# Cross attention in two pairs of items: context keys and values made in the stage ahead, scores on 32 lanes

## The chip, the cores and the metric

The kernel runs on one core of a Trainium2 chip, in one launch. The metric is the device time of that launch in microseconds, as the median of the runs.

## The reference, cut to what matters

Two decoder layers act on x of 16 batches x 256 tokens x 128 channels, with a context of 16 x 64 tokens x 96 channels. Each layer has an attention, a cross attention to the context and a feed-forward part; a layer norm without gain follows each of the six:

```
x = layernorm(x + linear_attention(x))
x = layernorm(x + cross_attention(x, ctx) + bo)
x = layernorm(x + gated_experts(x))
x = layernorm(x + self_attention(x))
x = layernorm(x + cross_attention(layernorm(x)*g+b, layernorm(ctx)*gi+bi))
x = layernorm(x + heads_and_experts(x))
```

Cross attention has 8 heads of 16 channels and 64 keys: q = x Wq, k = ctx Wk, v = ctx Wv, softmax(q k^T / 4) v, then Wo. All of it is float32.

## The kernel before

**Rounds and items.** Two rounds each take 8 batches, as 4 items of 2 batches (512 tokens, 4 tiles of 128). The six stages of a round run in order; within one, each engine goes through its own written list, and semaphores join the lists. `X(it)` and `Y(it)` are the two PSUM banks of item `it`, `XY(it)` both. SBUF tiles of a stage lie in the `arena`, one quarter an item, and the stages' tiles share its words.

**Cross attention before** (`c` is 0 for the first, 1 for the second; `s` the stage's number, 1 and 4). For each item TensorE turns the tokens (`transpose4`, L492), ScalarE copies them (`x_xT`), TensorE makes keys and both batches' values of the context (L575, L578) and the query (L581), ScalarE copies them (`x_kv`, `x_qT`). The keys of a batch are spread to 8 heads x 64 columns, with zeros where a channel is of another head (`x_K`): VectorE does batch 0 (L1650), GpSimd batch 1 (L2109) and the values' spread `x_V` (L2112). So scores of one tile are one matmul of 128 channels against 512 columns (L592), and one bank holds one tile with all heads. A half of an item is one batch: 2 tiles, 1,024 columns. VectorE takes the maximum over each 64 keys (L1658) and subtracts it (L1660), ScalarE takes the exponential (L1235), TensorE turns the eight squares (`turn`, L606), ScalarE copies (`keep_turned`, L1239). `values_and_sums` (L616, L620) multiplies with the values and with ones, on 32 columns of the array each; `invert` (L1246, L1248) makes 1/sum as exp(-ln), `divide` (L1665) multiplies it in, `project` (L498) applies Wo. `add_up_and_variance` adds the old x (L1568) and makes mean and variance (L1530, L1534), `rstd_of` on ScalarE the inverse deviation, `normalise_item` (L1548) the new x.

**Order before.** All lists go through items 0 to 3 for each step: turns, then keys, values and query, then the scores of batch 0 of all items, then those of batch 1 of all items. In the second half, turns of item `it + 1`, values of `it - 1` and the projection of `it - 2` alternate. The normalising of the stage follows the variances of all four items: in the first kind it stands in the experts' stage (`mean_squares`, L1556, then `scaled_tokens`), in the second kind in the stage itself, behind it `keep_keys` (L1983) of the heads stage.

**Second kind.** Its input is normalised again: `again` is the inverse deviation of the normalised x, from `mean_squares` and, on ScalarE, `made_again`; `x_xn` (L1643) is the token times it, `x_cn` (L1644) the normalised context, which TensorE turns (L566) and ScalarE scales (`x_cT`, L1220).

## Time and profile before

| | |
|---|---|
| median of 3 runs | 1634.47 us (1633.54 to 1635.11) |
| profiled execution | 1635.28 us, span 1633.2 us |
| mean granted TensorE clock | 0.922 of 2.4 GHz |
| TensorE busy | 1368.2 us, 84% |
| VectorE busy | 1240.1 us, 76% |
| ScalarE busy | 926.0 us, 57% |
| GpSimd busy | 328.8 us, 20% |

The profiled execution's own time is 2.1 us more than its span, which runs from the first to the last instruction. PE is TensorE, PEld its weight loads, DVE VectorE, ACT ScalarE, POOL GpSimd. A busy share is an average over stages, so it doesn't tell what a single stage waits for. A float32 matmul leaves two records (`x2`).

### The profile page before, as it was taken

How to read it: one execution, taken by the hardware profiler on the slowest of the kernel's cores; microseconds unless marked ns; L12 is line 12 of the kernel's file. 1: busy time of each engine (PE TensorE's matmuls, PEld its weight loads, DVE VectorE, ACT ScalarE, POOL GpSimd, SP SyncE). 2: the span in 40 equal slices, each digit the busy share in tenths (PEclk: the TensorE clock that was granted, in tenths of full speed). 3: DMA queues.
4: the chain of work that ended last, by engine and by line, in shares of the span. 5: the costliest groups of instructions: out<-in, count | busy, mean ns of one | idle time of the engine just before them, and what ended most of it. 6: DMA issues, size and time to landing. Idle time of an engine off the chain costs nothing.

```text
span 1633.2 us, 30173 instructions
## 1 busy us (share of the span) xinstructions
PE 1368.2 (84%) x11984; PEld 967.1 (59%) x11984; DVE 1240.1 (76%) x2497; ACT 926.0 (57%) x1831; POOL 328.8 (20%) x277
## 2 busy tenths in 40 slices
PE   4487899999988777998964969999999779789886
PEld 2446677777766454544444557777777565445443
DVE  0776799999885765777667679999998766667776
ACT  3544577777755354554463627777776455356543
POOL 0030453232331210000000314442424212100000
PEclk9797999999998797999986969999999888889998
DMA  9900111111100000000000001110100000000000
GB/s 300 278 26 1 39 56 37 37 40 30 31 21 1 10 1 0 2 2 1 1 26 1 1 7 52 43 46 28 46 26 25 17 1 1 1 1 2 1 1 27
DMA packets 79066, 51.84 MB, mean 32 GB/s; under 512 B 5968, under 2 KB 76521, under 8 KB 78672
## 3 DMA queue, kind: packets, MB, share of 16 engines
q1 hardware_dynamic: 74832, 41.82, 8.6%
q0 software_dynamic: 4096, 8.11, 1.8%
q8 instruction: 96, 1.57, 0.4%
q14 instruction: 42, 0.34, 0.1%
HBM read 19.20 MB, written 31.00 MB: 31 GB/s over the span
## 4 chain that ended last, share of the span: by engine, by line
PE 63%; DVE 30%; ACT 3%; issue 2%; SPq 1%; DMA 0%; DVEq 0%; ACTq 0%
PE PS L1073 8%; PE PS L804 8%; DVE arena L1857 5%; DVE xs L2001 4%; PE PS L1115 4%; PE PS L763 3%; PE PS L747 3%; PE PS L791 3%; DVE xs L1548 2%; PE PS L498 2%; DVE stats L1530 2%; PE PS L812 2%; PE PS L843 2%; DVE arena L1660 2%; DVE arena L1658 2%
## 5 line engine op out<-in xcount | busy, mean ns | idle before, releaser
L1469 ACT ACTIVATE arena<-PS 128x512 f32<-128x512 f32 x256 | 138.6, 594 | 150.1 <-PE PS L1073 150.1
L2001 DVE TENSOR_REDUCE xs<-PS 128x4 f32<-128x1024 f32 x128 | 156.0, 1224 | 73.1 <-PE PS L1062 73.1
L1073 PE MATMUL PS<-arena 32*128 32x256 f32 x1024 | 146.2, 403 | 27.4 <-DVE xs L2001 25.6
L1062 PE MATMUL PS<-arena 32*128 32x256 f32 x1024 | 143.7, 421 | 13.1 <-DVE xs L2001 10.2
L2168 POOL TENSOR_SCALAR arena<-arena 128x512 f32<-128x512 f32 x56 | 83.2, 1486 | 321.3 <-ACT arena L1332 321.3
L1073 PEld LDWEIGHTS PS<-arena 32*128 32x128 f32 x1024 | 92.8, 186 | 87.9 <-issue 83.0
L804 PE MATMUL PS<-arena 128*128 128x128 f32 (+1 forms) x1024 | 127.9, 278 | 12.7 <-DVE arena L1857 12.7
L804 PEld LDWEIGHTS PS<-arena 128*128 128x128 f32 x1024 | 119.1, 191 | 24.8 <-DVE arena L1857 24.6
L1857 DVE TENSOR_TENSOR arena<-PS,consts 128x1024 f32<-128x1024 f32 x64 | 78.4, 1225 | 40.2 <-PE PS L791 40.2
L1336 ACT ACTIVATE arena<-arena 128x512 f32<-128x512 f32 x64 | 40.3, 630 | 110.1 <-POOL arena L2168 89.9
L1062 PEld LDWEIGHTS PS<-arena 32*128 32x128 f32 x1024 | 86.4, 195 | 17.9 <-issue 13.7
L2210 POOL TENSOR_TENSOR arena<-arena 128x512 f32<-128x512 f32 x8 | 12.5, 1561 | 404.6 <-DVE arena L2027 404.6
L2127 POOL DMA_INDIRECT sent<-arena,row_no x64 | 65.5, 1023 | 137.9 <-DVE row_w L1818 59.8
L2137 POOL DMA_INDIRECT arena<-made,row_no x64 | 72.8, 1138 | 33.0 <-issue 18.7
L1864 DVE SCALAR_TENSOR_TENSOR arena<-PS,consts 128x1024 f32<-128x1024 f32 x64 | 77.8, 1215 | 2.0 <-PE PS L832 2.0
L2027 DVE SCALAR_TENSOR_TENSOR arena<-PS,r_w,arena 128x128 f32<-128x128 f32 x224 | 66.0, 343 | 14.4 <-PE PS L1134 14.4
L2109 POOL TENSOR_TENSOR arena<-arena,consts 128x512 f32<-128x512 f32 x16 | 24.7, 1542 | 251.8 <-ACT arena L1228 251.8
L832 PE MATMUL PS<-arena 64*128 64x128 f32 x1024 | 74.4, 285 | 1.1
L763 PE MATMUL PS<-arena,consts 128*128 128x512 f32 x128 | 70.9, 636 | 3.9 <-DVE arena L1833 3.9
L1134 PE MATMUL PS<-weights,arena 128*128 128x512 f32 x128 | 72.0, 645 | 1.4 <-DVE zs L2035 1.4
L498 PE MATMUL PS<-weights,arena 128*128 128x128 f32 x384 | 53.8, 290 | 22.0 <-DVE arena L1741 12.5
L747 PEld LDWEIGHTS PS<-weights,arena 128*128 128x128 f32 x256 | 50.7, 199 | 34.6 <-issue 30.7
(268 smaller groups left out, 3569.0 us busy)
## 6 DMA issues: line engine op xcount, KB each, us to landing
sent<-zero SPq DMA_DIRECT2D x8, 1024.0 KB, 10.3
made<-zero SPq DMA_DIRECT2D x8, 1024.0 KB, 10.4
made<-arena SPq DMA_DIRECT2D x60, 128.0 KB, 1.8
arena<-sent SPq DMA_DIRECT2D x52, 128.0 KB, 2.1
weights<-w_pack SPq DMA_DIRECT2D x1, 3592.0 KB, 11.5
x_in<-x SPq DMA_DIRECT2D x8, 256.0 KB, 6.2
out<-xs SPq DMA_DIRECT2D x8, 256.0 KB, 2.4
consts<-const_pack SPq DMA_DIRECT2D x1, 1320.0 KB, 13.3
```

What stands on the lines that cost most here:

```text
L498: mm = pe.matmul(dst[:, t * P:(t + 1) * P], lhsT=lhs[:, t * P:(t + 1) * P], rhs=w, start=True, stop=True)
L747: mm = pe.matmul(bank(j, 3)[:, b * GH * GM:(b + 1) * GH * GM], lhsT=g_xe[j][:, b], rhs=W("g_wf", e * GH * GM, GH * GM), start=True, stop=True)
L763: pe.matmul(bank(j, 3), lhsT=K("mid_sum"), rhs=g_sp[j][:, 1], start=True, stop=True).then_inc(*S["g_decay"].up(now))
L804: mm = pe.matmul(bank(j, 0)[:, at:end], lhsT=g_A[j][:, h, b], rhs=g_s[j][:, at:end], start=True, stop=True)
L832: mm = pe.matmul(bank(j, h % 2)[:, at:at + CAP], lhsT=g_sT[j][lanes, b, h // 2], rhs=g_qT[j][lanes, b, h // 2], start=True, stop=True)
L1062: mm = pe.matmul(max_banks(2 * m + part)[:, h % 2, t * T:(t + 1) * T], lhsT=m_Q[j][lanes, q, at:at + P], rhs=m_K[j][lanes, q, b * T:(b + 1 ...
L1073: mm = pe.matmul(PS[:, h, k * T:(k + 1) * T], lhsT=m_K[j][lanes, q, at:at + P], rhs=m_Q[j][lanes, q, b * T:(b + 1) * T], start=True, stop= ...
L1469: act.activation(m_P[i % 2][:, 4 * (g % 2) + h].rearrange("p k t -> p (k t)"), PS[:, h, :], ACT.Exp, scale=float(SD) ** -0.5).then_inc(*S[ ...
L1857: v.tensor_tensor(g_A[j], scores, over(over(K("causal"), 1, IB), 1, GH), ALU.mult).then_inc(*S["g_Am"].up(now))
L1864: v.scalar_tensor_tensor(by_head(u), in0=scores, scalar=-1.0, in1=over(K("causal"), 1, GH * IB), op0=ALU.mult, op1=ALU.mult).then_inc(*S[" ...
L2001: v.tensor_reduce(mx.rearrange("p t h -> p h t"), max_banks(s).rearrange("p h (t k) -> p h t k", k=T), AX.X, ALU.max, negate=True).then_in ...
L2168: pool.tensor_scalar(g_ln[u % 2][:, 0], g_ln[u % 2][:, 0], 1e18, None, ALU.min).then_inc(*S["g_cut_qk"].up(now))
```

## The change

- **Context ahead.** A new `context` on TensorE stands at the end of the linear attention and of the self attention. It makes keys and values into `Y(it)`, for the first kind after each item's variance. ScalarE's copy `keep_context` moves with it, between the `rstd_of` of the items; for the second kind `x_cn`, its turn and `x_cT` move too. The context's tiles get words (`CONTEXT_AT`) that the stage ahead doesn't use at its end.
- **Scores on 32 lanes.** `x_K` has, for each batch, 128 columns: for each 32 channels (two heads), 2 x 64 columns, zero where the head is the other one. It is made by VectorE in one instruction an item; GpSimd makes only `x_V`. A score matmul takes 32 channels against 128 columns. A half of an item is now 4 heads of all 4 tiles.
- **Two pairs.** The lists of the three engines are written out: items 0 and 1 go through both halves, then 2 and 3, with the end of the first pair between the steps of the second. The signal `x_less_max` counts in that order (`less_at`).
- **End of the first kind.** The add, variance and inverse deviation of item 3 move into the experts' stage, behind `scaled_tokens(0)`; `made_again` is split in its two parts. In the second kind items 0 and 1 are normalised before the add of item 3.
- **GpSimd** adds the row `bo` once the item of x is made, and not once `x_v` is there.

The diff, without counts of signals and with unchanged lines left out:

```diff
+CONTEXT_AT = 4112
...
+        def less_at(c, it, half):
+            return 2 * ITEMS * c + 4 * (it // 2) + 2 * half + it % 2 + 1
...
-        x_cn = al(CC)
         x_xT = al(TOK)
-        x_cT = al(P, parts=CC)
         x_qT = al(TOK)
-        x_kv = al(3 * D)
-        x_K = al(IB, BANK)
-        x_V = al(IB, D)
         x_P = al(TILES, BANK)
         x_xn = [a.rearrange("p t (a d) -> p (t a) d", d=D)[:, 0:TILES] for a in x_P]
         x_mx = al(TILES, XH)
         x_rs = al(TOK)
+        al = Arena(items, CONTEXT_AT)
+        x_cn = al(CC)
+        x_cT = al(P, parts=CC)
+        x_kv = al(3 * D)
+        x_K = al(IB, P)
+        x_V = al(IB, D)
...
+                context(now, 0)
+            def context(now, c):
+                wk, wv = (wctx[:, (2 * c + n) * D:(2 * c + n + 1) * D] for n in range(2))
+                pe.wait_ge(*S["ctx_loaded"].at(now, ITEMS * 32))
+                if c:
+                    for it in items:
+                        pe.wait_ge(*S["s_PT_kept"].at(now, it + 1))
+                        pe.wait_ge(*S["c_made"].at(now, it + 1))
+                        pe.transpose(Y(it)[0:CC, 0:P], x_cn[it], ident).then_inc(*S["cT_made"].up(now))
+                for it in items:
+                    if c:
+                        pe.wait_ge(*S["cT_kept"].at(now, it + 1))
+                    else:
+                        pe.wait_ge(*S["var_made"].at(now, it + 1))
+                    cT = x_cT[it] if c else ctx_t[:, it]
+                    kv = Y(it)[:, c * P:c * P + 3 * D]
+                    pe.matmul(kv[:, 0:P], lhsT=wk, rhs=cT, start=True, stop=True)
+                    for b in range(IB):
+                        for half in range(2):
+                            mm = pe.matmul(kv[64 * half:64 * half + 64, (b + 1) * D:(b + 2) * D],
+                                           lhsT=cT[:, b * KV:(b + 1) * KV], rhs=wv, start=True, stop=True)
+                    mm.then_inc(*S["x_kv"].up(now))
...
+                def turn_in(it):
                     if c:
                         pe.wait_ge(*S["l_made"].at(now, it + 1))
-                        transpose4(X(it), x_xn[it])
-                        pe.transpose(Y(it)[0:CC, 0:P], x_cn[it], ident).then_inc(*S["xT_made"].up(now))
+                        transpose4(X(it), x_xn[it]).then_inc(*S["xT_made"].up(now))
                     else:
                         pe.wait_ge(*S["x_made"].at(now, (s - 1) * ITEMS + it + 1))
                         transpose4(X(it), xs[:, it]).then_inc(*S["xT_made"].up(now))
-                wk, wv = (wctx[:, (2 * c + n) * D:(2 * c + n + 1) * D] for n in range(2))
-                pe.wait_ge(*S["ctx_loaded"].at(now, ITEMS * 32))
-                for it in items:
-                    cT = x_cT[it] if c else ctx_t[:, it]
+                def query(it):
                     pe.wait_ge(*S["xT_kept"].at(now, s * ITEMS + it + 1))
-                    pe.matmul(Y(it)[:, 0:P], lhsT=wk, rhs=cT, start=True, stop=True)
-                    for b in range(IB):
-                        for half in range(2):
-                            mm = pe.matmul(Y(it)[64 * half:64 * half + 64, (b + 1) * D:(b + 2) * D],
-                                           lhsT=cT[:, b * KV:(b + 1) * KV], rhs=wv, start=True, stop=True)
-                    mm.then_inc(*S["x_kv"].up(now))
                     pe.matmul(X(it), lhsT=W(f"x{c}_wq"), rhs=x_xT[it], start=True, stop=True
                               ).then_inc(*S["x_q"].up(now))
-                for b in range(IB):
-                    for it in items:
-                        if b:
-                            pe.wait_ge(*S["x_less_max"].at(now, c * IB * ITEMS + it + 1))
-                        else:
-                            pe.wait_ge(*S["x_q_kept"].at(now, c * ITEMS + it + 1))
-                        pe.wait_ge(*S[f"x_K{b}"].at(now, c * ITEMS + it + 1))
-                        for t in range(HALF):
-                            at = (HALF * b + t) * P
-                            mm = pe.matmul(XY(it)[:, t], lhsT=x_qT[it][:, at:at + P], rhs=x_K[it][:, b],
-                                           start=True, stop=True)
-                        mm.then_inc(*S["x_scores"].up(now))
+                def scores(it, two):
+                    if two:
+                        pe.wait_ge(*S["x_less_max"].at(now, less_at(c, it, 0)))
+                    else:
+                        pe.wait_ge(*S["x_q_kept"].at(now, c * ITEMS + it + 1))
+                        pe.wait_ge(*S["x_K"].at(now, c * ITEMS + it + 1))
+                    for t in tiles:
+                        for n in sides:
+                            g = 2 * two + n
+                            lanes = slice(LANES * g, LANES * (g + 1))
+                            mm = pe.matmul(XY(it)[:, n, t * P:(t + 1) * P], lhsT=x_qT[it][lanes, t * P:(t + 1) * P],
+                                           rhs=x_K[it][lanes, t // HALF], start=True, stop=True)
+                    mm.then_inc(*S["x_scores"].up(now))
...
-                    for h in range(4):
-                        for t in range(HALF):
-                            o = XY(it)[:, h // 2, h % 2 * T + t * P:h % 2 * T + (t + 1) * P]
-                            mm = pe.transpose(o, x_P[it][:, HALF * b + t, h * P:(h + 1) * P], ident)
+                        pe.wait_ge(*S["x_less_max"].at(now, less_at(c, it, 1)))
+                    for n in sides:
+                        for t in tiles:
+                            mm = pe.transpose(XY(it)[:, n, t * P:(t + 1) * P],
+                                              x_P[it][:, 2 * b + n, t * P:(t + 1) * P], ident)
...
+                turn_in(0)
+                turn_in(1)
+                query(0)
+                turn_in(2)
+                query(1)
+                scores(0, 0)
+                turn_in(3)
+                query(2)
+                scores(1, 0)
+                query(3)
+                scores(2, 0)
+                scores(3, 0)
+                scores(0, 1)
+                scores(1, 1)
                 turn(0, 0)
-                for it in items:
-                    if it + 1 < ITEMS:
-                        turn(it + 1, 0)
-                    turn(it, 1)
-                    if it >= 1:
-                        values_and_sums(it - 1)
-                    if it >= 2:
-                        project(it - 2)
-                values_and_sums(ITEMS - 1)
-                project(ITEMS - 2)
-                project(ITEMS - 1)
+                turn(0, 1)
+                turn(1, 0)
+                scores(2, 1)
+                turn(1, 1)
+                values_and_sums(0)
+                scores(3, 1)
+                values_and_sums(1)
+                turn(2, 0)
+                project(0)
+                turn(2, 1)
+                turn(3, 0)
+                project(1)
+                turn(3, 1)
+                values_and_sums(2)
+                values_and_sums(3)
+                project(2)
+                project(3)
...
+                context(now, 1)
...
-                layernorm(now, 0)
+                rstd_of(now, 0, 0)
+                for it in range(1, ITEMS):
+                    rstd_of(now, 0, it)
+                    keep_context(now, 0, it - 1)
+                keep_context(now, 0, ITEMS - 1)
+            def keep_context(now, c, it):
+                act.wait_ge(*S["x_kv"].at(now, c * ITEMS + it + 1))
+                act.activation(x_kv[it], Y(it)[:, c * P:c * P + 3 * D], ACT.Copy).then_inc(*S["x_v"].up(now))
...
+                keep_in(0)
+                keep_in(1)
+                keep_query(0)
+                keep_in(2)
+                keep_query(1)
+                keep_in(3)
+                keep_query(2)
+                keep_query(3)
+                exponentials(0, 0)
+                exponentials(1, 0)
+                exponentials(0, 1)
+                keep_turned(0, 0)
+                exponentials(1, 1)
+                keep_turned(0, 1)
+                keep_turned(1, 0)
+                exponentials(2, 0)
+                keep_turned(1, 1)
+                exponentials(3, 0)
+                invert(0)
+                exponentials(2, 1)
+                invert(1)
+                keep_turned(2, 0)
+                exponentials(3, 1)
+                keep_turned(2, 1)
+                keep_turned(3, 0)
+                keep_turned(3, 1)
+                invert(2)
+                invert(3)
+                for it in range(ITEMS if c else ITEMS - 1):
+                    rstd_of(now, s, it)
...
-                made_again(now, 0)
+                made_again(now, 0, 0)
+                rstd_of(now, 1, ITEMS - 1)
+                made_again(now, 0, 1)
...
-                layernorm(now, 3)
+                for it in items:
+                    act.wait_ge(*S["cT_made"].at(now, it + 1))
+                    act.activation(x_cT[it], Y(it)[0:CC, 0:P], ACT.Identity, scale=ccols[:, 0:1], bias=ccols[:, 1:2]
+                                   ).then_inc(*S["cT_kept"].up(now))
+                rstd_of(now, 3, 0)
+                for it in range(1, ITEMS):
+                    keep_context(now, 1, it - 1)
+                    rstd_of(now, 3, it)
+                keep_context(now, 1, ITEMS - 1)
...
-                    v.tensor_tensor(x_K[it][:, 0].rearrange("p (h k) -> p h k", k=KV), over(x_kv[it][:, 0:KV], 1, XH),
-                                    over(K("kv_heads"), 2, KV), ALU.mult).then_inc(*S["x_K0"].up(now))
-                for b in range(IB):
-                    for it in items:
-                        v.wait_ge(*S["x_scores"].at(now, (c * IB + b) * ITEMS + it + 1))
...
+                def less_max(it, half):
+                    v.wait_ge(*S["x_scores"].at(now, (c * IB + half) * ITEMS + it + 1))
+                    both = slice(2 * half, 2 * half + 2)
+                    sc = XY(it).rearrange("p g (h k) -> p g h k", k=KV)
+                    mx = x_mx[it][:, both]
+                    v.tensor_reduce(mx, sc, AX.X, ALU.max).then_inc(*own.next())
+                    v.wait_ge(*own.all())
+                    v.tensor_tensor(x_P[it][:, both].rearrange("p g (h k) -> p g h k", k=KV), sc,
+                                    over(mx, 3, KV), ALU.subtract).then_inc(*S["x_less_max"].up(now))
...
+                less_max(0, 0)
+                less_max(1, 0)
+                less_max(0, 1)
+                less_max(1, 1)
+                less_max(2, 0)
+                less_max(3, 0)
+                less_max(2, 1)
                 divide(0)
-                for it in items:
-                    if it + 1 < ITEMS:
-                        divide(it + 1)
-                    if it >= 1:
-                        add_up_and_variance(now, s, it - 1)
-                add_up_and_variance(now, s, ITEMS - 1)
+                less_max(3, 1)
+                divide(1)
+                add_up_and_variance(now, s, 0)
+                add_up_and_variance(now, s, 1)
+                divide(2)
+                divide(3)
+                add_up_and_variance(now, s, 2)
                 if c:
-                    normalise(now, s)
+                    normalise_item(now, s, 0)
+                    normalise_item(now, s, 1)
+                    add_up_and_variance(now, s, 3)
+                    normalise_item(now, s, 2)
+                    normalise_item(now, s, 3)
...
+                add_up_and_variance(now, 1, ITEMS - 1)
...
+                v.wait_ge(*S["rms_made"].at(now, 2 * ITEMS + 3))
+                for it in items:
+                    v.tensor_scalar(x_cn[it], ctx_k[:, it], mv[:, it, TILES, 0:1], rstd[:, it, TILES:TILES + 1],
+                                    ALU.subtract, ALU.mult).then_inc(*S["c_made"].up(now))
...
-                    pool.tensor_tensor(x_K[it][:, 1].rearrange("p (h k) -> p h k", k=KV), over(x_kv[it][:, KV:2 * KV], 1, XH),
-                                       over(K("kv_heads"), 2, KV), ALU.mult).then_inc(*S["x_K1"].up(now))
-                for it in items:
...
-                add_row(now, "bo", "x_v", 0)
+                add_row(now, "bo", "x_made", 0)
```

## Rows read from the trace of the kernel before

**Rows 1.** The page, part 1: busy time, share of the span, instructions.

```profile
PE 1368.2 (84%) x11984; PEld 967.1 (59%) x11984; DVE 1240.1 (76%) x2497; ACT 926.0 (57%) x1831; POOL 328.8 (20%) x277
```

**Rows 2.** Windows over the two cross attentions of round 1: length, then each engine's busy time.

```profile
89.10:145.40 56.30, 45.33 (x320) 28.11 (x320) 37.79 (x89) 29.69 (x48) 13.77 (x12) 0.89 0.07 19
...
540.30:608.10 67.80, 53.60 (x338) 33.00 (x339) 46.96 (x110) 34.08 (x57) 12.81 (x11) 0.83 0.03 7
```

**Rows 3.** Timeline, first cross attention, entry: start, length, engine, line, operation.

```profile
81.49 0.69 DVE L1568 TENSOR_TENSOR zs<-PS,x_in 128x512 f32<-128x512 f32 x1 [0.40 <-PE PS L498]
...
89.10 4.16 DVE L1548 TENSOR_SCALAR xs<-zs,mv,rstd 128x128 f32<-128x128 f32 x16
...
90.24 4.19 PE L492 MATMUL PS<-consts,xs 128*128 128x128 f32 x16 [6.11 <-DVE xs L1548]
...
102.08 13.90 PE L592 MATMUL PS<-arena 128*128 128x512 f32 x32
...
104.00 1.23 DVE L1658 TENSOR_REDUCE arena<-PS 128x16 f32<-128x1024 f32 x1 [1.55 <-PE PS L592]
...
106.40 1.21 DVE L1658 TENSOR_REDUCE arena<-PS 128x16 f32<-128x1024 f32 x1
```

**Rows 4.** Timeline, same stage, middle and end.

```profile
116.19 1.07 PE L606 MATMUL PS<-consts,arena 128*128 128x128 f32 x8 [0.21 <-DVE arena L1660]
...
117.29 1.02 ACT L1239 ACTIVATE arena<-PS 128x1024 f32<-128x1024 f32 x1 [0.15 <-PE PS L606]
...
122.83 0.64 PE L616 MATMUL PS<-arena 128*32 128x256 f32 x8
...
124.84 0.60 ACT L1246 ACTIVATE arena<-PS 128x512 f32<-128x512 f32 x1 [0.44 <-PE PS L620]
...
126.13 0.69 DVE L1665 TENSOR_TENSOR arena<-PS,arena 128x512 f32<-128x512 f32 x1 [2.92 <-ACT arena L1248]
...
128.46 1.16 PE L498 MATMUL PS<-weights,arena 128*128 128x128 f32 x8
...
142.99 0.14 DVE L1556 TENSOR_TENSOR again<-rstd 128x12 f32<-128x12 f32 x1
...
145.44 0.16 DVE L1556 TENSOR_TENSOR again<-rstd 128x4 f32<-128x4 f32 x1
```

**Rows 5.** Timeline, second cross attention and the end of the stage ahead.

```profile
515.76 1.23 DVE L1962 TENSOR_TENSOR arena<-PS,consts 128x1024 f32<-128x1024 f32 x1 [5.41 <-PE PS L913]
...
528.98 7.31 PE L930 MATMUL PS<-arena 128*128 128x128 f32 x64
...
540.34 0.13 DVE L1556 TENSOR_TENSOR again<-rstd 128x12 f32<-128x12 f32 x1
...
541.89 0.69 DVE L1643 TENSOR_TENSOR arena<-xs,again 128x512 f32<-128x512 f32 x1
...
562.20 1.22 DVE L1658 TENSOR_REDUCE arena<-PS 128x16 f32<-128x1024 f32 x1 [1.55 <-PE PS L592]
...
601.18 7.01 DVE L1548 TENSOR_SCALAR xs<-zs,mv,rstd 128x128 f32<-128x128 f32 x16
```

**Rows 6.** Timeline, start of the heads stage: matmuls on 32 lanes.

```profile
610.43 1.15 PE L1062 MATMUL PS<-arena 32*128 32x256 f32 x16 [1.46 <-ACT arena L1445]
...
616.23 2.09 PE L1062 MATMUL PS<-arena 32*128 32x256 f32 x16
```

**Rows 7.** Windows: length, busy times, granted clock (PEclk; 1.00 is 2.4 GHz).

```profile
88.50:95.00 6.50, 4.76 (x20) 3.62 (x22) 4.72 (x23) 2.74 (x6) 0.00 (x0) 0.50 0.56 161
...
95.50:103.00 7.50, 7.50 (x43) 4.21 (x42) 2.77 (x4) 4.36 (x8) 5.76 (x4) 1.00 0.00 0
...
116.00:120.00 4.00, 2.49 (x21) 2.31 (x22) 3.93 (x5) 3.46 (x4) 0.00 (x0) 1.00 0.02 4
...
520.90:525.10 4.20, 1.97 (x17) 1.50 (x14) 4.13 (x4) 3.89 (x16) 0.00 (x0) 1.00 0.00 0
...
525.50:528.50 3.00, 2.58 (x13) 2.19 (x12) 0.28 (x3) 3.00 (x10) 0.00 (x0) 0.50 0.00 0
```

105 lines of the change are left out of this document (43 added, 62 removed).

## The prediction

> **What bounds the kernel now.** I read the page's busy shares first [rows 1]: TensorE is busy 84% of the span and VectorE 76%, neither full, so stages must be read one by one. The windows over the two cross attentions of the first round [rows 2] come next: 56.3 us with TensorE "busy" 45.3 and VectorE 37.8, and 67.8 us with 53.6 and 47.0. The second round repeats both within 0.5 us, so each sum below is taken twice. Then the timeline of both. The reader is to see three stretches in a row: an entry in which VectorE waits (4.16 us of normalising begins at 89.10, the first `L1658` at 104.00) while TensorE works through four items in file [rows 3]; a middle in which VectorE runs eight maxima-and-subtract pairs back to back, one each 2.40 us (104.00 to 106.40) and ACT and TensorE follow it; and an end in which little overlaps: the last pair is over at 123.2, the next stage's first instruction `L1556` comes at 142.99 [rows 4]. VectorE's 19.2 us in the middle is the one stretch that the change leaves alone. What it can win lies before and behind.
>
> **Entry, first kind.** From the end of the turns (90.24 + 4.19) to the first scores at 102.08 TensorE spends 7.65 us on four items [rows 3]: 1.9 each. A 512-column matmul is 0.87 (13.90 for 16), so keys and values are 1.05 of it, 4.2 in all. They go into the tail ahead, where TensorE waits: there each item's add and variance takes 1.90 on VectorE (81.49 to 89.10 for four), and one item's context fits between. Only the fourth, released at 89.2, is not covered: the clock is at 1.2 GHz there [rows 7], so it takes about 1.8 and the first turn starts at 91.05 and not 90.24. Its copies on ScalarE lie in the same tail, free but for that. The other gain is that scores of item 0 no longer stand behind four turns and four queries. By hand: turn 0 ends 91.9, turn 1 92.8, query 0 at the low clock, twice 0.87, 94.5, its copy 95.55; turn 2 and query 1 fill TensorE to 96.2; scores 0 start there.
>
> Scores are 8 matmuls of 128 columns on 32 lanes, 16 records. Columns streamed stay 2,048 an item, but neighbouring matmuls use different lanes. The nearest row [rows 6] is the heads stage's: 16 records on 32 lanes, 256 columns, 1.15 us at 2.4 GHz and 2.09 at 1.2. From below: if only streaming counts and two groups of lanes overlap, 8 x 0.22 / 2 = 0.87. From above: no overlap, 1.74. I take 1.15, since that row has the same number of loads of 128 weights. Before, the same share of scores was 1.74. So the first pair on VectorE starts at 97.5 and not at 104.0: 6.5 gained. The keys' spread, `L1650`, was one of 512 columns (0.69 for a product of that size [rows 5]) and is one of 256 now; it ends near 95, ahead of its use, and GpSimd loses its half.
>
> **Middle.** Scores (0, second half) stand behind query 3 and the first halves of items 2 and 3, which need their copies: ready at 104.0. VectorE has done two pairs by 102.3, so it waits 1.7. Then pairs at 104.05, 106.4, 108.8, 111.2 run through. Transposes of item 0 (1.07 for eight, copy 1.02 [rows 4]) begin at 106.55. TensorE stands still from 105.1, so there is a stretch of 3.7 us with one 0.87 burst in it. In [rows 7] the clock stayed at 2.4 GHz with 2.49 of 4 us busy from 116 on, but it was at 1.2 from 525.5 after 1.97 of 4.2 us busy. I charge a fall near 109: two sets of transposes at double length, 1.1 us on what follows. The sixth pair ends at 113.6, the seventh at 116.0. The written order then puts `divide(0)` ahead of the eighth: it needs values 0 (1.9, 122.83 to 124.84 to the copy), logarithm and exponential (1.29, 124.84 to 126.13) [rows 4]. Values 0 start at 113.3, so x_rs is there at 116.85 and the divide holds VectorE until 117.55; the eighth pair ends at 119.95. Of eight pairs that is 22.45 us, 3.3 more than now: this is what the interleaving costs.
>
> **End.** From there, by the same durations: inverses 1 at 119.6; transposes of item 2 at 118.2 to 121.5, of item 3 at 121.5 and 123.8 to 124.7; values 2 and 3 to 128.4; inverses 127.95 and 129.85; last projection 130.6 to 131.5. Adds of items 0 and 1 are hidden at 120.65 and 123.5; that of item 2 ends at 132.45. Item 3's moves behind the first tokens of the experts: first squares at 133.0 (142.99 before), second squares 137.95, where 145.44 stood [rows 4]. The second decides, for TensorE's logits stand behind the turn of item 1 and ScalarE's first copy behind `rstd_of(1, 3)`. Gain 7.5, less 1.1 for the clock: 6.4.
>
> **Second kind.** In the self attention ahead VectorE has 5.41 us without work before 515.76 [rows 5]: four normalised contexts, each on 96 columns, hide there even at the 0.69 of 512. The context's transposes and matmuls come behind TensorE's last product (528.98 + 7.31 = 536.3). ScalarE then does four copies of the transposed context, 0.4 each (an estimate from 1.02 for 1,024 columns), and only behind them the four inverse deviations, with a context copy of 0.5 between two. The third is ready at 540.5 where it was wanted at 540.34, and the squares' power stands behind the fourth context copy: the first scaled tokens come at 542.5 for 541.89. GpSimd now multiplies values beside VectorE's normalising; the row at 601.18 (7.01 for 16 against 4.16 at 89.10 [rows 3, 5]) prices such company at up to 0.7 an item: 0.7 more on entry. Then turns at 1.8 an item (1.04 of normalising, 0.69 of scaling, no context), queries at the low clock while TensorE is full, scores 0 at 550.4, VectorE's first pair at 551.7. It was 562.20: 10.5 gained. The same middle and end take 35.0 to the add of item 2 (97.5 to 132.45): 586.7. Then two normalisings, add 3, two more, with GpSimd beside them: 1.05 + 1.8 + 2.2 + 1.8 + 1.7 = 595.2, where the last ended at 608.1 (601.18 + 7.01). The next instruction of VectorE, `keep_keys`, stands behind exactly that in the chain. Gain 13.0, less 1.1: 11.9.
>
> **Sum.** Twice (6.4 + 11.9) = 36.6 on the profiled execution's 1635.3 (span 1633.2): 1598.7. It lies 0.8 above the median of the runs, 1634.47, so 1598. SP's context load waits for the same count, sooner; its buffers are read by then. Rows added by GpSimd start on the item and end long before their use.
>
> A page speaks against the order: the Trainium skill, TensorEngine Tiling (Array Packing), Key Properties, says that changing the tiling mode drains TensorE. Scores on 32 lanes now stand between full-array transposes; no row here has that very switch, and by that rule the sum would be a little longer, within what the upper price of the scores already allows. The same skill, TensorE: Matmul & The Clock Gate, Part 1: The HAM clock gate, says that activity lifts the throttle; the trace agrees (1.2 GHz from 525.5, after the gaps of [rows 7]), and it would make the thinner middle the risk, which is the fourth rival's ground.
>
> **Rivals.** (1) Scores at 0.87 and the clock held: 1.5 + 1.1 a stage, 4 stages, 10.4 less: 1588. For it: [rows 7] at 116 to 120; against: 1.15 measured with four lane groups. (2) Lanes do not overlap, or drain: 0.55 more in six of eight scores on the way, 3.3 a stage: 1611. For it: nothing but two groups instead of four; against: [rows 6] shows 16 records in 1.15 where streaming one by one is 3.5. (3) The next stage waits for something else: the heads stage's early chain does not move with the last normalising, and the second kind gives nothing: 1598 + 24 = 1622. Against: the instruction behind 608.1 follows at once. (4) Slower: TensorE stays at 1.2 GHz in these stages, since scores fill a quarter of the array and gaps stand between. Its work there, at 1.2 GHz: turns 4.2, queries 8 x 0.87 = 7.0, scores 8 x 2.09 = 16.7, transposes 16 x 0.87 = 13.9 (1.07 less the last one's tail, doubled), values 8 x 1.9 = 15.2, projections 8 x 0.95 = 7.6: 64.6, back to back. First kind: 91 + 64.6 + 6.5 behind it = 162, 16.7 late; second: 543.3 + 64.6 + 4.6 = 612.5, 4.4 late. Total 42: 1677. It decides once about half of that work is at 1.2 GHz. Against: it ran at 1.2 GHz only until 95 and at 2.4 from 95.5, five microseconds after the turns had begun [rows 3, 7], and the new entry is as full.
>
> **Numbers.** Forecast 0.60, (1) 0.18, (2) 0.13, (3) 0.05, (4) 0.03, no measurable change 0.01. The range from 1585 to 1612 leaves out (3), (4) and tails of (1) and (2). A difference of under 0.2%, 3.3 us, could not be told from none. Faster 0.96, same 0.01, slower 0.03.
>
> **What would show it.** First subtract pair near 97.5 and 551.7, scores 1.15 long; a wait of VectorE near 102.3 and one for `divide(0)`; experts' first squares near 133; the last normalising of the second kind near 595 plus the 7.5 of the first. Wrong if the scores take 1.7, if the granted clock is 1.2 GHz through the middle, or if the stages behind start early and wait.

## The result, and the profile after

The changed kernel takes 1607.03 us (median of 4, 1606.57 to 1607.82) and the kernel before, run beside it, 1634.79 (4 runs). The ratio is 0.9829, 95% interval 0.9812 to 0.9846: faster by 1.7%, 27.8 us. Forecast were 36.5 us, 1598, in a range from 1585 to 1612. The profiled execution's span is 1605.0 us, 28.2 less than 1633.2.

The page, part 1, of the kernel after; it answers to [rows 1]. VectorE's busy time is what it was, and TensorE's is 18 us less:

```profile
PE 1350.3 (84%) x12368; PEld 973.3 (61%) x12368; DVE 1241.8 (77%) x2497; ACT 923.6 (58%) x1831; POOL 302.3 (19%) x261
```

Windows over the two cross attentions, as in [rows 2] (the second one to the end of its last normalising). Of 56.3 us 52.9 are left, and of 67.8 55.6:

```profile
87.45:140.35 52.90, 42.31 (x390) 30.75 (x390) 40.45 (x90) 28.63 (x46) 7.10 (x6) 0.82 0.07 20
537.19:592.75 55.56, 42.99 (x396) 30.75 (x395) 44.38 (x106) 30.19 (x50) 4.71 (x5) 0.83 0.03 8
```

The timeline of the first kind, against [rows 3, 4]:

```profile
87.45 7.56 DVE L1634 TENSOR_SCALAR xs<-zs,mv,rstd 128x128 f32<-128x128 f32 x16
...
90.80 2.25 POOL L2219 TENSOR_TENSOR zs<-xs,consts 128x512 f32<-128x512 f32 x2
...
95.49 1.16 PE L620 MATMUL PS<-arena 32*128 32x128 f32 x16 [0.78 <-DVE arena L1735]
...
96.69 1.22 DVE L1744 TENSOR_REDUCE arena<-PS 128x16 f32<-128x1024 f32 x1 [0.34 <-PE PS L620]
...
100.17 3.51 PE L620 MATMUL PS<-arena 32*128 32x128 f32 x64
...
102.84 1.23 DVE L1744 TENSOR_REDUCE arena<-PS 128x16 f32<-128x1024 f32 x1 [1.11 <-PE PS L620]
...
107.73 3.65 PE L633 MATMUL PS<-consts,arena 128*128 128x128 f32 x16 [1.21 <-ACT arena L1298]
...
111.31 2.08 PE L620 MATMUL PS<-arena 32*128 32x128 f32 x16
...
113.32 1.97 PE L633 MATMUL PS<-consts,arena 128*128 128x128 f32 x8
...
119.28 0.69 DVE L1751 TENSOR_TENSOR arena<-PS,arena 128x512 f32<-128x512 f32 x1 [3.36 <-ACT arena L1305]
...
119.89 1.22 DVE L1744 TENSOR_REDUCE arena<-PS 128x16 f32<-128x1024 f32 x1
...
135.58 0.17 DVE L1642 TENSOR_TENSOR again<-rstd 128x12 f32<-128x12 f32 x1 [0.51 <-ACT rstd L1214]
...
140.21 0.16 DVE L1642 TENSOR_TENSOR again<-rstd 128x4 f32<-128x4 f32 x1 [0.51 <-ACT rstd L1214]
```

Three things are to be seen. VectorE's 16 normalisings, 4.16 us before, are 7.56, and GpSimd (POOL) works beside them. The first pair and a wait in the third (1.11, forecast 1.7) are there. In the middle 16 scores on 32 lanes take 2.08 us at 111.31, which is the length of [rows 6] at 1.2 GHz, and `divide(0)` comes at 119.28 behind a wait of 3.36. Windows of the same stretch show the granted clock (the column behind the busy time):

```profile
97.00:106.00 9.00, 7.21 (x92) 1.00 0.00 0
107.00:116.00 9.00, 8.27 (x48) 0.50 0.01 2
117.00:135.00 18.00, 15.60 (x196) 1.00 0.00 1
```

TensorE's clock fell to 1.2 GHz for ten microseconds (106.6 to 116.8), after a stretch with 7.21 of 9 us busy.

The timeline of the second kind, against [rows 5]:

```profile
537.19 0.14 DVE L1642 TENSOR_TENSOR again<-rstd 128x12 f32<-128x12 f32 x1
...
548.38 1.23 DVE L1744 TENSOR_REDUCE arena<-PS 128x16 f32<-128x1024 f32 x1 [1.38 <-PE PS L620]
...
570.05 1.21 DVE L1744 TENSOR_REDUCE arena<-PS 128x16 f32<-128x1024 f32 x1
...
589.86 2.88 DVE L1634 TENSOR_SCALAR xs<-zs,mv,rstd 128x128 f32<-128x128 f32 x8
589.98 0.21 ACT L1212 ACTIVATE rstd<-mv 128x4 f32<-128x4 f32 x1 [4.28 <-DVE mv L1620]
590.33 1.07 ACT L1519 ACTIVATE arena<-PS 128x512 f32<-128x512 f32 x2
590.96 0.50 PEld L992 LDWEIGHTS PS<-arena,weights 128*128 128x128 f32 x2 [2.17 <-ACT arena L1519]
...
594.78 0.75 DVE L2086 TENSOR_SCALAR arena<-PS,cols 128x512 f32<-128x512 f32 x1 [2.03 <-PE PS L997]
```

`keep_keys` (`L2086`) came at once behind the last normalising before; now VectorE waits 2.03 us for it. The queue behind it can be read upwards: TensorE's keys (`L992`) waited for ScalarE's first copy of the heads stage (`L1519`), and that copy stood behind the inverse deviation of item 3 (`L1212`), which had waited for VectorE's late variance.

Where the 28.2 us are, from the same landmarks in both traces (first round, second round; minus is gained; the second kind starts at the third deviation, the first `L1642` of that stage):

| stretch | forecast | measured |
|---|---|---|
| start of the kernel to the first normalising | 0 | -1.65 |
| first kind, to the second squares (`L1642`; 56.3 before) | -6.4, -6.4 | -3.6, -3.1 |
| experts and self attention (394.9 before) | 0 | +2.1, +1.9 |
| second kind, to `keep_keys(0)` (67.8 before) | -11.9, -11.9 | -10.2, -10.2 |
| heads stage and what follows (283.5 and 223.0 before) | 0 | -2.2, -1.3 |

The first row is hardly the change's doing: in the fourteen traces of this study the first normalising lies anywhere between 86.3 and 89.8, and kernels with the same instructions up to there lie apart as well (87.45 here, 86.54 in noend, 88.94 in rstd).

### The profile page after: what moved, and what is told of

It reads as the page before. It is cut to its first block, busy times and chain, and to the rows that moved or that the text cites. A ratio compares the mean times of both kernels' runs of the same rounds, so it can differ in the third digit from the quotient of the medians.

```text
span 1605.0 us, 30915 instructions
## 1 busy us (share of the span) xinstructions
PE 1350.3 (84%) x12368; PEld 973.3 (61%) x12368; DVE 1241.8 (77%) x2497; ACT 923.6 (58%) x1831; POOL 302.3 (19%) x261
## 4 chain that ended last, share of the span: by engine, by line
PE 65%; DVE 27%; ACT 4%; issue 3%; SPq 1%; DMA 0%; DVEq 0%; ACTq 0%
PE PS L1123 8%; PE PS L853 8%; DVE arena L1956 5%; DVE xs L2104 4%; PE PS L1165 4%; PE PS L812 3%; PE PS L796 3%; PE PS L840 3%; DVE xs L1634 3%; PE PS L861 2%; PE PS L633 2%; PE PS L892 2%; DVE stats L1616 2%; PE PS L869 2%; PE PS L505 2%
## 5 line engine op out<-in xcount | busy, mean ns | idle before, releaser
L853 PEld LDWEIGHTS PS<-arena 128*128 128x128 f32 x1024 | 119.1, 191 | 25.0 <-DVE arena L1956 24.8
L505 PE MATMUL PS<-weights,arena 128*128 128x128 f32 x384 | 53.8, 290 | 21.7 <-DVE arena L1839 12.5
L881 PEld LDWEIGHTS PS<-arena 64*128 64x128 f32 x1024 | 62.1, 187 | 15.3 <-ACT arena L1448 13.3
## 6 DMA issues: line engine op xcount, KB each, us to landing
made<-zero SPq DMA_DIRECT2D x8, 1024.0 KB, 10.2
```

What stands on the lines that cost most here:

```text
L505: mm = pe.matmul(dst[:, t * P:(t + 1) * P], lhsT=lhs[:, t * P:(t + 1) * P], rhs=w, start=True, stop=True)
L853: mm = pe.matmul(bank(j, 0)[:, at:end], lhsT=g_A[j][:, h, b], rhs=g_s[j][:, at:end], start=True, stop=True)
L881: mm = pe.matmul(bank(j, h % 2)[:, at:at + CAP], lhsT=g_sT[j][lanes, b, h // 2], rhs=g_qT[j][lanes, b, h // 2], start=True, stop=True)
```

## The experiments

Each kernel was timed in five rounds or more beside the kernel before, whose median lay between 1634.4 and 1636.3. Two kernels whose intervals overlap are not told apart by their times. A trace is of one execution, and that can lie off the median: pool's took 1604.9 us for a median of 1600.0, fill's 1599.1 for 1604.0. In sum:

| run | us | ratio (95%) |
|---|---|---|
| context | 1643.6 | 1.0045 (1.0030 to 1.0059) |
| context_pool | 1619.9 | 0.9896 (0.9877 to 0.9916) |
| lanes | 1637.1 | 1.0008 (0.9999 to 1.0017) |
| lanes_pool | 1619.5 | 0.9894 (0.9877 to 0.9910) |
| noend | 1601.7 | 0.9796 (0.9778 to 0.9813) |
| fill | 1604.0 | 0.9804 (0.9789 to 0.9819) |
| pool | 1600.0 | 0.9774 (0.9754 to 0.9793) |
| order | 1608.7 | 0.9824 (0.9805 to 0.9843) |
| rstd | 1607.0 | 0.9829 (0.9802 to 0.9855) |
| noend_pool | 1595.5 | 0.9747 (0.9731 to 0.9763) |
| noend_pool_fill | 1599.1 | 0.9768 (0.9752 to 0.9784) |
| split_end | 1594.7 | 0.9760 (0.9742 to 0.9779) |

**The parts alone: context, lanes.** First the context ahead with the rest as before (512-column scores, half of the spread keys on GpSimd), but for the row `bo`, which GpSimd adds as early as in the change:

```diff
                     tokens_out(Y(it), a_yT[it], W("a_wo")).then_inc(*S["y_made"].up(now))
+                context(now, 0)
...
-                    pe.matmul(Y(it)[:, 0:P], lhsT=wk, rhs=cT, start=True, stop=True)
```

> Only the context's keys and values move into the stage ahead; scores, halves and order as in the kernel before. Theory (each part gives what it takes off TensorE's list): 4.2 us of TensorE leave each entry, less 0.8 that the fourth item pushes the first turn, less 1.2 that ScalarE's longer tail costs the second kind, plus its dearer low-clock form there (1.8 an item instead of 1.05 for two items): 3.4 and 4.5 a stage, 16 us in two rounds, 1619. Rival (the context was hidden, and the whole gain is the order's): under 5 us, 1630 or more.

Then the same with scores on 32 lanes, order and end still as before:

```diff
-        x_K = al(IB, BANK)
+        x_K = al(IB, P)
```

> As the run named context, with the scores on 32 lanes as well, items still in the old order and the old end. Theory: VectorE's pairs bound the middle, so shorter scores (1.15 for 1.74) only bring the first pair 0.6 earlier, 2.4 us in all: 1616. Rival (the lanes hurt through the clock): TensorE stands still between scores and turns, falls to 1.2 GHz, and the turns and values behind it take longer: 2 to 4 us a stage slower than the run named context, 1627 to 1635, with a granted clock of 0.5 in the middle.

The context alone made the kernel slower, by 8 us; with the lanes it stood where it began. Neither of the two theories had this, and the rival of lanes forecast a kernel slower than context, not one 6.4 us faster. Its timeline at the entry (context):

```profile
87.82 10.81 DVE L1606 TENSOR_SCALAR xs<-zs,mv,rstd 128x128 f32<-128x128 f32 x16
...
98.55 2.48 DVE L1707 TENSOR_TENSOR arena<-arena,consts 128x512 f32<-128x512 f32 x4
...
98.71 3.45 POOL L2183 TENSOR_TENSOR zs<-xs,consts 128x512 f32<-128x512 f32 x1 [0.42 <-DVE xs L1606]
...
106.91 1.22 DVE L1715 TENSOR_REDUCE arena<-PS 128x16 f32<-128x1024 f32 x1 [5.88 <-PE PS L618]
```

and its window with the clock:

```profile
93.50:103.50 10.00, 5.93 (x13) 0.50 0.00 0
```

The 16 normalisings fill 10.81 us, GpSimd's last addition beside the spread of the keys (`L1707`) takes 3.45, TensorE's turns stand apart, and its clock is still at 1.2 GHz at 103.5. The first pair comes at 106.9, later than before the change. Two causes are possible, GpSimd beside VectorE or the clock by itself.

**GpSimd held back: context_pool, pool, lanes_pool.** GpSimd starts on the values when VectorE has made the last spread keys; the row `bo` follows as before:

```diff
             def cross_attention(now, c):
+                pool.wait_ge(*S["x_K"].at(now, (c + 1) * ITEMS))   # S["x_K0"] in context_pool
                 for it in items:
```

> The kernel before with the context's keys and values made in the tail ahead, as in the run named context, and GpSimd's work on keys and values held back until VectorE has made its half of the spread keys. Theory (GpSimd's company with VectorE's normalising ate the gain of the move: 16 blocks took 10.81 us and turned the context run slower, 1643.6): the blocks take 4.2 to 5, the first pair of the first kind comes at 102 to 104 and not at 106.9, and the time falls to 1628 to 1635. Rival (the clock did it: it stayed at 1.2 GHz until 103.5, since TensorE's entry is thinner without the context's work): the blocks are quick, the clock still low until about 103, the pair at 105 or later, 1638 to 1644.

> The changed kernel with GpSimd held back: it multiplies the values only once VectorE has made the spread keys of all four items, so it no longer works beside VectorE's normalising. Theory (that company is what stretches the normalising: 16 blocks took 7.56 us from 87.45 after the change and 4.16 before it): the 16 blocks take about 4.2 again, the first subtract pair of the first kind comes 1 to 2 us sooner than 96.7, in the second kind 0.5 sooner than 548.4, together 3 to 5 us over four stages, 1602 to 1604. Rival (the normalising is paced by the turns on TensorE, which reuse their room, and not by GpSimd): the blocks spread out over the same time, 1607 within 1.

> The kernel before with the context in the tail ahead and scores on 32 lanes (as the run named lanes), GpSimd held back until VectorE has made the spread keys, order and end as before the change. Theory (GpSimd's company is what cost the lanes run its gain, as it cost the context run 23.7 us): like the context with GpSimd held back, 1619.9, with scores 0.6 us shorter each and no half of the keys left to GpSimd, so a first pair at 97 and a time of 1612 to 1620. Rival (with the old order the shorter scores leave TensorE thin, the clock falls in the middle as in the lanes run, where it was at 1.2 GHz from 108.6 to 122.2): 1621 to 1630.

The timeline of context_pool:

```profile
87.39 4.16 DVE L1606 TENSOR_SCALAR xs<-zs,mv,rstd 128x128 f32<-128x128 f32 x16
...
94.10 4.04 POOL L2174 TENSOR_TENSOR arena<-arena,consts 128x512 f32<-128x512 f32 x4 [93.15 <-DVE arena L1707]
...
98.10 1.22 DVE L1715 TENSOR_REDUCE arena<-PS 128x16 f32<-128x1024 f32 x1 [4.14 <-PE PS L618]
```

and the same window as above:

```profile
93.50:103.50 10.00, 10.00 (x25) 1.00 0.00 0
```

One wait more on an engine for which nobody is seen to wait in these stages gave 23.7 us (1643.6 to 1619.9), more than the theory asked. The normalisings take 4.16 again, the turns follow closely, and the clock is at 2.4 GHz from 93: GpSimd's company was the cause, and the low clock its consequence. The wait holds back the products and the additions together, so no run tells which of them costs how much. On the changed kernel the same line gave 7.0 us (pool):

```profile
89.76 4.17 DVE L1634 TENSOR_SCALAR xs<-zs,mv,rstd 128x128 f32<-128x128 f32 x16
...
98.19 1.23 DVE L1744 TENSOR_REDUCE arena<-PS 128x16 f32<-128x1024 f32 x1 [2.92 <-PE PS L620]
```

The first pair is 8.4 us behind the first normalising, where it was 9.2: that is the theory's way, in its place. The middle, 23.2 us from the first to the last subtract pair, is 20.6 here, since the clock was low for 3.4 us instead of ten. That this too is GpSimd's doing is not shown: in the first round of rstd, a run told below that changes nothing in this stage, GpSimd works beside the normalising (7.56) and the fall is as short:

```profile
98.18 1.22 DVE L1745 TENSOR_REDUCE arena<-PS 128x16 f32<-128x1024 f32 x1 [0.34 <-PE PS L620]
...
118.63 1.22 DVE L1745 TENSOR_REDUCE arena<-PS 128x16 f32<-128x1024 f32 x1
```

```profile
108.60:112.00 3.40, 2.77 (x13) 0.50 0.00 0
```

From first to last pair that is 20.45 us, in its second round 23.3. The long middle stands in five of six first kinds of after, noend and rstd, and in none of the six of pool, noend_pool and split_end, so a link is likely. What is shown is the 7.0 us by the times, and 0.8 and 1.0 us of them in the entries of the first kind. Pool's trace, of its slowest execution, is only 2.0 us shorter than that of the change and can't tell where the rest is. The Trainium skill, SBUF — State Buffer, Who interferes with whom, has the rule: a scalar operation of VectorE in its two-port mode and one of GpSimd shut each other out of a shared pair of ports. The traces agree in the effect, 4.16 us alone, 7.56 and 10.81 in company; the mode itself no trace names.

With GpSimd held back, scores on 32 lanes are worth nothing by themselves (lanes_pool 1619.5, context_pool 1619.9): the first pair is 0.5 us sooner, but in the old order VectorE's eight pairs take 16.7 us to the start of the last in either, and what follows sets the end. The rival's clock did fall (1.2 GHz from 103.3 to 113.6), without a price: the pairs take 16.7 us with it and without it.

**The end: noend, order, rstd.** In noend item 3's add is back in the stage and all normalising behind the four adds:

```diff
                 add_up_and_variance(now, s, 2)
+                add_up_and_variance(now, s, 3)
                 if c:
-                    normalise_item(now, s, 0)
...
+                    normalise(now, s)
```

> The changed kernel with the two pairs, but the add of item 3 and the normalising back in their old order. Theory: VectorE does the same work back to back with or without it, and in the second kind the new order makes ScalarE wait 4.28 us in its inverse deviation of item 3 with the heads stage's first copy behind it; so the end's order is worth nothing: 1607 plus or minus 2. Rival (the end's order is what the pairs live from): about 2 us a stage, 1615.

In order the last scores and the last subtract pair go first:

```diff
-                values_and_sums(0)
                 scores(3, 1)
+                values_and_sums(0)
...
-                divide(0)
                 less_max(3, 1)
+                divide(0)
```

> The changed kernel with the last scores put ahead of the first values on TensorE, and the first divide behind the eighth subtract pair on VectorE. Theory (the written order makes VectorE wait 3.4 us for the divide, and this is what the interleaving costs): the eighth pair follows the seventh at once, the wait of VectorE moves behind it and is shorter by a pair's 2.4, so 1.5 to 2.4 us a stage come back: 1598 to 1601. Rival (the end is set by TensorE's values and projections, which now start 1.2 us later for the scores ahead of them): the second squares stay within 1 us of where they are, 1604 to 1610.

In rstd ScalarE's last inverse deviation of the second kind moves:

```diff
-                for it in range(ITEMS if c else ITEMS - 1):
+                for it in range(ITEMS - 1):
...
                 keep_in(now, 1)
+                rstd_of(now, 4, ITEMS - 1)
```

> The changed kernel with ScalarE's last inverse deviation of the second kind queued behind the heads stage's first two copies. Theory (the first copy of that stage stood behind an operation that waits for VectorE's variance, 4.28 us idle before it, and TensorE waited 1.77 for the copy): the first keys are kept 1 to 2 us sooner than 594.8, 2 to 4 us over two rounds: 1603 to 1605. Rival (VectorE's last normalising, which ended at 592.7, is what decides and the copy only came with it; or that normalising now waits for the late deviation): 1607 or up to 2 us more.

Neither theory nor rival of noend had this: the changed end costs, by the medians 5.4 us (the two intervals just touch, at 0.9813 and 0.9812). In the first kind the second squares come 19.4 us behind the last pair's start, where the change has 20.3; they decide, and between the two squares stand now an add, a variance and the scaled tokens. Both rounds together that is 2.0 us. The experts and the self attention were 1.8 and 2.3 us shorter too, which the moved add doesn't explain, for it stands ahead of them. Order gained the wait and lost it again, though not as its rival said; its timeline:

```profile
116.03 1.21 DVE L1744 TENSOR_REDUCE arena<-PS 128x16 f32<-128x1024 f32 x1
...
118.80 0.69 DVE L1751 TENSOR_TENSOR arena<-PS,arena 128x512 f32<-128x512 f32 x1 [0.30 <-ACT arena L1305]
...
138.89 0.16 DVE L1642 TENSOR_TENSOR again<-rstd 128x4 f32<-128x4 f32 x1 [0.51 <-ACT rstd L1214]
```

The last pair starts 18.1 us behind the first (23.2 in the change), but the second squares 22.9 behind that (20.3). Counted from the first normalising they come 2.6 us sooner in this round; in the second, where the two are 20.65 and 24.8, they are 2.0 later, both more than the rival's 1 us. The stages between take 2.2 us more in the first round and 2.1 less in the second, and the sum is nothing. In the second kind both add up to 46.5 us, for 46.4. The 3.36 us that VectorE waits for `divide(0)` were not the price that I took them for.

In rstd the new wait is gone, with what I expected in place, 22.6 us from the last pair to `keep_keys(0)` for 24.7; the timeline there:

```profile
588.92 0.21 ACT L1212 ACTIVATE rstd<-mv 128x4 f32<-128x4 f32 x1 [0.15 <-DVE mv L1621]
...
591.60 0.74 DVE L2087 TENSOR_SCALAR arena<-PS,cols 128x512 f32<-128x512 f32 x1
```

The timed median did not move (1604.3 to 1613.2 in five runs), as the rival said; with such a spread the theory's 2 to 4 us are not ruled out. In the trace the gain is still there at `keep_keys(3)`, 2.6 and 2.3 us, and the rest of the heads stage takes 2.1 and 1.4 more.

**The clock: fill.** In TensorE's gap in the middle the scores of item 3's first half are computed twice more; the work has no use, it writes the same values again:

```diff
                 scores(1, 1)
+                scores(3, 0, "x_fill")
                 turn(0, 0)
+                scores(3, 0, "x_fill")
                 turn(0, 1)
```

> The changed kernel with the scores of item 3's first half made three times, the second and third time in TensorE's two gaps of the middle, with the same values, and VectorE's pair of that item waiting for the third. Theory (the clock's fall is the cost of the middle): the granted clock stays at 2.4 GHz, the wait ahead of the first divide (3.36 us in the first kind, 1.84 in the second) shrinks to about 0.9 as the hand schedule has it, 2.5 to 3 us in the first kind and 1.3 to 1.7 in the second: 8 to 9 us in all, 1598. Rival (the written order makes the wait): under 2 us, 1605 or more, although the clock is held.

A window of fill over the whole middle and end:

```profile
94.00:134.00 40.00, 32.79 (x398) 1.00 0.01 2
```

More work made the stage shorter. The clock stays at 2.4 GHz, and the last pair starts 19.5 us behind the first and not 23.2 (second kind 19.5, not 21.7). The wait for `divide(0)` is 0.68 in both kinds (3.36 and 1.84 in the change), so most of it is the fall's and not the written order's. The earlier last pair is worth 11.8 us over four stages, and the median fell by 3.0, which is not clear of noise (0.9789 to 0.9819 against 0.9812 to 0.9846). In the second round the experts and the self attention, to the second squares of the second kind, were 401.6 us long, where this kernel's own first round had 397.0.

**Together: noend_pool, noend_pool_fill, split_end.** The edits of noend and pool in one kernel, then with fill on top:

> The changed kernel with both: item 3's add back in the stage and all normalising behind it (as the run noend, 1601.7), and GpSimd held back (as the run pool, 1600.0). Theory (two separate costs, 5.4 and 7.0 us, that add up): 1594 to 1597. Rival (the end as written in the change puts one item's normalising beside GpSimd's work and the same company is what both take away): 1598 to 1602.

> The kernel of noend_pool with the scores of item 3's first half computed twice more in TensorE's gap ahead of the first transposes (work without use, that keeps the clock from falling in the middle). Theory (the clock's fall costs 3 us in the middle of a stage, half of which comes back at its end): the granted clock stays at 2.4 GHz through the middle, the divide's start comes 18.9 us behind the first pair and not 21 or more, 1588 to 1592. Rival (the fall only moves to a later stretch, where it costs as much): within 2 us of noend_pool.

noend_pool is at 1595.5: the two costs add up. With the filling work the median is 3.6 us higher, where on the changed kernel it was 3.0 lower; neither is clear of noise (here 0.9752 to 0.9784 against 0.9731 to 0.9763), but the 1588 to 1592 of the theory are out. It does what it should in the stages (first to last pair 19.5 us for 20.6 or more), and the loss stands outside them: from the second squares of the first kind to those of the second kind 400.2 and 400.4 us, where noend_pool has 398.3 and 395.9, and from the first round's `keep_keys(0)` to the second round's first normalising 285.7 for 281.5. A window some 331 us behind the second squares, in noend_pool and then in noend_pool_fill:

```profile
465.00:468.00 3.00, 2.75 (x20) 1.00 0.26 66
```

```profile
465.00:468.00 3.00, 3.00 (x16) 0.50 0.19 49
```

The same is between the kernel after, and then pool, whose same stretches are 399.0 and 396.4 us long:

```profile
471.50:475.50 4.00, 4.00 (x21) 0.57 0.20 51
```

```profile
471.50:475.50 4.00, 2.55 (x30) 1.00 0.19 49
```

Over all fourteen traces that stretch of the first round, nearly the same instructions in each, is 396.2 to 398.3 us long in the eight whose clock is at 2.4 GHz from 300 us behind the second squares to 60 before its end, and 397.3 to 403.3 in the six with a fall in it. The second round keeps a fall from being the whole cause: there five stretches whose fall begins 329.6 to 329.9 us behind the second squares are 395.9 to 396.9 us long, as short as the two without one (396.3 and 396.7), and the seven whose fall begins at 330.8 to 332.0 are 398.1 to 401.9. Why a later fall should cost more, no run tells.

Last, pool with the first kind's end as before the change, and in the second kind the interleaved end with rstd's edit:

```diff
                 add_up_and_variance(now, s, 2)
+                if not c:
+                    add_up_and_variance(now, s, 3)
```

> The changed kernel with GpSimd held back, item 3's add back in the stage in the first kind, and in the second kind the ends interleaved as in the change, but ScalarE's last inverse deviation queued behind the heads stage's first two copies. Theory (the ends are worth something in the second kind once that queue is mended: in the run rstd the first keys were kept 22.6 us behind the last pair, in noend_pool 24.5; item 3's move in the first kind costs 0.9 and is taken back): first keys 22.6 behind the last pair, second squares 19.4 behind it, 1591 to 1593. Rival (what the heads stage gets sooner it gives back before the next stage, as the timed median of the run rstd says): 1595 to 1597.

1594.7, no different from noend_pool (their intervals overlap), and between the ranges of theory and rival. Both landmarks of the theory are there (first keys 22.6 us behind the last pair, second squares 19.4), and what they give is given back, as the rival says. The second round shows it best, for there both kernels reach the second kind within 0.05 us of each other: `keep_keys(0)` comes 1.83 sooner than in noend_pool and `keep_keys(3)` 0.08. In the first round `keep_keys(0)` comes at 584.60 for 586.10 and `keep_keys(3)` at 611.22 for 611.16, but there split_end had begun the second kind 1.5 us sooner. Either version beats both kernels: 2.4 or 2.5% faster than before, 0.7% faster than the change.

## Why the prediction was right, and where it was off

The direction, the range and most of the mechanism held. Of 36.6 us 28.2 came. The four stages themselves gave 27.1 (6.7 of 12.8 and 20.4 of 23.8); that the total is near this is luck, for the stretches that were put at nothing lost 3.9 and gained 5.1, which happen to cancel. Step by step:

- **Entry, first kind.** Forecast the first pair 8.4 us behind the start of the normalising (97.5 from 89.10), measured 9.2; scores 1.15, measured 1.16. What failed is a sentence at the end of the sum, that GpSimd's rows start on the item and end long before their use. It looked at who waits for them, not at whom they run beside. I priced such company in the second kind only (0.7) from the very row that shows it, and charged none in the first. It cost 0.8 at the entry directly. With it gone, and item 3's add back in the stage, the kind takes 48.1 us (noend_pool, 86.30 to 134.41), where my working of 7.5 without the clock gives 48.8 (89.10 to 137.95).
- **Middle.** The wait near 102 was 1.11 (forecast 1.7), the wait for `divide(0)` came where I put it, and the clock fell 19.2 us behind the first normalising, where I had 19.9. The term mis-sized is the fall's: 1.1 charged. From first to last pair I had 20.05 and 1.1 more; it was 23.2 in the first kind and 21.7 in the second. fill, with no fall, shows 19.5. So the fall costs 3.7 and 2.2, for it lasts ten and seven microseconds and takes in the scores, the turns and the values ahead of the divide, not two sets of transposes. Where it lasted 3.4 us in the same instructions (rstd, first round) it cost 1.0, about what I charged: its length was mis-sized. What sets the length stays open.
- **End, first kind.** 20.4 from the last pair to the second squares, measured 20.3. The sum held, yet the comparison did not: the old end would have been at 19.4, so moving item 3 lost 0.9.
- **Second kind.** Third deviation to first pair 11.4, measured 11.2; company in the normalising is there. The last normalising ended at 592.7, relative to the last pair 0.8 sooner than forecast. That `keep_keys` follows at once was wrong: ScalarE's queue carried item 3's deviation ahead of the next stage's copy, 2.03 us. This was the third rival's mechanism at a fraction of its price. The run rstd removes it, and the median doesn't move.
- **Stages between.** Forecast at nothing; the experts and the self attention lost 3.9, the heads stages gained 3.5. The clock fell once more in the self attention. What decides where it falls, and what that costs, was not settled.
- **The rivals.** None came in. Of the first, its price for scores shows where they run in a row (3.51 for four sets), and the clock was not held. Whether the 0.28 more of a set that stands alone is a drain or only its tail, no run tells. The second, that lanes do not overlap or that a switch drains: 1.16, and TensorE goes from transposes to scores and back at 111.31 and 113.32 without a gap between records (the ends of matmuls are modelled). The fourth: 2.4 GHz from 93, and 1.2 for ten of the 24 us of the middle.

What the parts are worth, with GpSimd held back: context ahead 16 us (1636.3, the kernel beside it, to 1619.9), 32 lanes nothing alone, the two pairs of items on top of both 24 (1619.5 to 1595.5), the moved ends a loss of 4.5 (to 1600.0, with overlapping intervals). Of the 24, 7.8 in the first round and 6.4 in the second are in the second kind (from the start of the last normalising ahead of it to `keep_keys(0)`, 56.6 to 48.8 us in the first round), and 3.6 and 3.3 in the first (51.7 to 48.1). Holding GpSimd back gave the changed kernel 7.0, noend 6.1, lanes 17.7 and context 23.7: the interleaved order hides most of the cost.

## What to carry to other kernels

When work moves ahead, ask what the engine that it frees starts sooner, and beside whom. An engine with 20% load and no one waiting for it cost up to 24 us here, and one wait in front of it was the best single edit of the study. Price a fall of the clock by all of the work in its length, and don't trust a gain that only one stage's landmarks show: look for it at the last landmark of the next stage, and in the second round.

## What was not expected of the hardware

- VectorE's 16 normalisings of 128x128 took 4.16 us alone, 7.56 beside GpSimd's products of 256 columns and its additions, 10.81 beside products of 512 and the same additions. GpSimd's addition of 512 columns took 1.08 to 1.13 us in the kernels with scores on 32 lanes and 1.25 to 1.32 in before, context and context_pool (why, no run tells), 1.14 to 1.20 beside the normalising in after, and 2.21 (after, at 95.09) and 3.45 (context, at 98.71) beside VectorE's spread of the keys.
- 16 records of scores on 32 lanes took 1.16 us when alone and 0.88 (3.51 for 64) in a row, at 2.4 GHz, and 2.08 at 1.2.
- After a fall in the same place of the stage the clock stayed at 1.2 GHz for ten microseconds in the kernel after and for 3.4 in pool and noend_pool. In rstd it was 3.4 in the first round and ten in the second, with the same instructions in that stage.
- Stretches of nearly equal instructions differ by up to 7 us in 400 (395.9 to 403.3), all those over 398.3 us with a fall of the clock 330.7 us or more behind their start.
